# Spread gathers, narrow bias rows and a new instruction order in an 8-core transformer block

## The edit

Three things. The eight gathers of the ffn weights are no longer issued in one block: each is a job of its own and waits for an exponential, five exponentials apart from the 24th before the last stage. The two bias rows are no longer made of full-width operations on 128 x 1024: the biases are loaded as columns (128 x 2 x 8), split into three bf16 parts by five small operations, and written by six transfers into rows 0 to 2 of a zeroed tile; this begins once output unit O of tile 3 is done, not tile 7. And the scheduler gets longer landing times, other urgencies, paces and idle terms, which moves the order on all engines.

```diff
-LANDS = {"token": 4.8, "feature": 2.6, "zrow": 1.7, "zout": 1.4, "zback": 3.2, "turn": 2.0, "store": 2.4, "resid": 3.8}
+LANDS = {"token": 8.1, "feature": 3.2, "zrow": 5.5, "zout": 1.5, "zback": 5.0, "turn": 5.3, "store": 4.4,
+         "resid": 6.9, "bcol": 3.0}
...
+    first = 2 * BASE[3]
+    for c in range(8):
+        job("pool", "wf", c, ("made", ("K", 7, 7)), ("exp", first - 24 + 5 * c))
+    job("sp", "bcol", 0, ("made", ("O", 3, 1)))
+    job("pool", "biasrow", 0, ("made", ("O", 3, 1)))
+    job("pool", "biasrow", 1, ("bcol", 0), ("biasrow", 0))
+    job("sp", "brow", 0, ("biasrow", 1))
...
-URGENT = {"ycopy": 1.7, "evict": 3.1, "exp": -1.1, "mask": 7.4, "bound": 7.6, "cmax": 3.9, "croot": 11.9,
...
-PACE = [1.162, 1.073, 1.016, 0.992]
-IDLE = [-0.1, 0.01, 0.01, -0.0]
+URGENT = {"ycopy": 1.7, "evict": 2.1, "exp": -3.5, "mask": 10.8, "bound": 5.8, "cmax": 2.8, "croot": 8.9,
...
+PACE = [0.684, 1.071, 1.027, 0.993]
+IDLE = [-0.07, 0.13, 0.08, 0.09]
...
-            G.tensor_copy(out=row[:], in_=b[:]).then_inc(s_brow, 1)
-            G.wait_ge(s_brow, n + 1)
-            G.tensor_tensor(out=rest[:], in0=b[:], in1=row[:], op=ALU.subtract).then_inc(s_brow, 1)
...
+        def bias_ground():
+            G.wait_ge(s_unit, UNIT_N["O", 3, 1])
+            G.memset(brow[:], 0.0).then_inc(s_bpart, 1)
+            G.memset(bsel[:], 0.0).then_inc(s_bpart, 1)
+            G.wait_ge(s_bpart, 2)
+            G.memset(bsel[0:3, :], 1.0).then_inc(s_bpart, 1)
+
+        def bias_parts():
+
+            G.wait_ge(s_bcol, 32)
+            G.tensor_copy(out=bpart[:, 0], in_=bcol[:]).then_inc(s_bpart, 1)
+            for j in range(1, 3):
+                G.wait_ge(s_bpart, 2 * j + 2)
+                G.tensor_tensor(out=bcol[:], in0=bcol[:], in1=bpart[:, j - 1], op=ALU.subtract).then_inc(s_bpart, 1)
+                G.wait_ge(s_bpart, 2 * j + 3)
+                G.tensor_copy(out=bpart[:, j], in_=bcol[:]).then_inc(s_bpart, 1)
...
                 G.wait_ge(s_sel, 8)
                 G.wait_ge(s_unit, UNIT_N["K", 7, 7])
-                for c in range(8):
-                    G.indirect_dma_start(out=wfb[:, c, :], out_offset=None, in_=wf_d,
-                                         in_offset=IndirectOffsetOnAxis(gcol[:, c:c + 1], 0)
-                                         ).then_inc(s_wf[c], 16)
+                G.wait_ge(s_exp, 2 * BASE[3] - 23 + 5 * key)
+                G.indirect_dma_start(out=wfb[:, key, :], out_offset=None, in_=wf_d,
+                                     in_offset=IndirectOffsetOnAxis(gcol[:, key:key + 1], 0)
+                                     ).then_inc(s_wf[key], 16)
...
+                S.dma_start(out=bcol[:, 0, :], in_=bp_d[0].rearrange("(p f) -> p f", p=128)).then_inc(s_bcol, 16)
+                S.wait_ge(s_bf, 16)
+                S.dma_start(out=bcol[:, 1, :], in_=bfb[0:1, :]).then_inc(s_bcol, 16)
...
+                S.wait_ge(s_bpart, 8)
+                for i in range(2):
+                    for j in range(3):
+                        S.dma_start(out=brow[j:j + 1, i, :], in_=bpart[:, j, i, :]).then_inc(s_brow, 16)
```

More of the change, by code:

```diff
@@ L205, in job_us @@
             "x1root": 0.9, "ln3": 0.74, "turn": 1.25, "fadd": 0.6, "fstat": 1.51, "froot": 0.9, "final": 1.34,
-            "finish": 0.68, "store": 0.4, "resid": 0.4, "ones": 0.2, "load": 0.6}[kind]
-LANDS = {"token": 4.8, "feature": 2.6, "zrow": 1.7, "zout": 1.4, "zback": 3.2, "turn": 2.0, "store": 2.4, "resid": 3.8}
+            "finish": 0.68, "store": 0.4, "resid": 0.4, "ones": 0.2, "load": 0.6, "wf": 1.0, "bcol": 0.9,
+            "biasrow": 2.0, "brow": 3.0}[kind]
+LANDS = {"token": 8.1, "feature": 3.2, "zrow": 5.5, "zout": 1.5, "zback": 5.0, "turn": 5.3, "store": 4.4,
+         "resid": 6.9, "bcol": 3.0}
 LAG = {"pe": 0.37, "dve": 0.3, "act": 0.26, "pool": 0.17, "sp": 0.2}
@@ L381, in jobs_of @@
     return jobs, lead, fills, attention
-URGENT = {"ycopy": 1.7, "evict": 3.1, "exp": -1.1, "mask": 7.4, "bound": 7.6, "cmax": 3.9, "croot": 11.9,
[L385 to L389, removed]
-PACE = [1.162, 1.073, 1.016, 0.992]
-IDLE = [-0.1, 0.01, 0.01, -0.0]
+URGENT = {"ycopy": 1.7, "evict": 2.1, "exp": -3.5, "mask": 10.8, "bound": 5.8, "cmax": 2.8, "croot": 8.9,
+          "negc": -8.0, "zrow": 0.2, "zinv": 1.2, "zout": 18.8, "zback": 10.5, "rstd": 0.5, "final": 1.5,
+          "fadd": -8.0, "store": -0.2, "zstat": -2.4, "x1": -3.9, "resid": 15.7, "stats": -0.8, "weights": 9.5,
+          "turn": 2.8, "x1root": -9.9, "ln3": -4.3, "finish": -0.9, "zroot": -10.9, "zadd": 2.7, "xstat": 9.5,
+          "ones": -14.1, "square": 0.1, "feature": 3.4, "fstat": 4.3, "apply": 2.2, "ynorm": -0.3, "froot": -3.8,
+          "norm": 1.2, "token": 0.4, "load": -1.0, "brow": -3.1, "wf": -2.4, "bcol": -0.2, "biasrow": 5.4}
+PACE = [0.684, 1.071, 1.027, 0.993]
+IDLE = [-0.07, 0.13, 0.08, 0.09]
 SWITCH = 0.1
@@ L516, in make_order @@
         sp.append((at + last_at[j] + 1.2, "tailstore", s))
-    row_at = landed["ycopy", 29] + 1.0
-    for i in range(3):
-        pool.append((row_at + 9.0 * i, "biasrow", i))
     pool.append((-400.0, "load", 0))
@@ L522, in make_order @@
     pool.append((landed["made", ("Q", 3, 7)] + 0.5, "wp", 0))
-    pool.append((landed["made", ("K", 7, 7)] + 0.5, "wf", 0))
     pool.append((landed["made", ("V", 7, 2, 1)] + 0.5, "bf", 0))
@@ L561 @@
 FADD_N = numbers(DVE_Q, "fadd")
-BROWS = 16
 def build_nc():
@@ L667, in build_nc @@
     ln3T = [over("ln3Ta", [128, 8, 128], BF16, "bvb", 2048), ln3Tb]
-    brow = [over(f"brow{i}", [128, C], BF16, "QY", 2048 * i) for i in range(2)]
+    brow = over("brow", [128, 2, C], BF16, "QY")
     bsel = over("bsel", [128, 128], BF16, "QY", 4096)
     tst = over("tst", [128, 4, 64], F32, "QY", 4608)
-    brest = [over(f"brest{i}", [128, C], F32, "QY", 8192 + 4096 * i) for i in range(2)]
+    bcol = over("bcol", [128, 2, 8], F32, "QY", 5632)
+    bpart = over("bpart", [128, 3, 2, 8], BF16, "QY", 5696)
     ln3t = [ln3, over("ln3t", [128, C], BF16, "wvb", 8192)]
@@ L756, in build_nc @@
     s_done = sem("s_done")
+    s_bcol = sem("s_bcol")
+    s_bpart = sem("s_bpart")
     s_brow = sem("s_brow")
@@ L990, in tail_begin @@
             bank = tail_ps[s - 12][:, eh, :]
-            PE.matmul(bank, bsel[:], brow[0][:, 512 * eh:512 * eh + 512], start=True, stop=False)
+            PE.matmul(bank, bsel[:], brow[:, 0, 512 * eh:512 * eh + 512], start=True, stop=False)
             for c in range(7):
@@ L1001, in tail_o @@
             if s == 12:
-                PE.wait_ge(s_brow, BROWS)
+                PE.wait_ge(s_brow, 96)
                 PE.wait_ge(s_ynorm, 62)
@@ L1028, in tail_f @@
                 bank = tail_ps[s - 12][:, eh, :]
-                PE.matmul(bank, bsel[:], brow[1][:, 512 * eh:512 * eh + 512], start=True, stop=False)
+                PE.matmul(bank, bsel[:], brow[:, 1, 512 * eh:512 * eh + 512], start=True, stop=False)
                 for c in range(8):
@@ L1606, in pool_engine @@
                 mask(key)
+            elif kind == "biasrow" and key == 0:
+                bias_ground()
             elif kind == "biasrow":
[L1608 to L1611, removed]
+                bias_parts()
             elif kind == "wp":
@@ L1681, in sync_engine @@
                 S.dma_start(out=zb[:], in_=zscr_d[key].partition_broadcast(64)).then_inc(s_zback, 16)
+            elif kind == "bcol":
+                S.wait_ge(s_unit, UNIT_N["O", 3, 1])
+                S.dma_start(out=bcol[:, 0, :], in_=bp_d[0].rearrange("(p f) -> p f", p=128)).then_inc(s_bcol, 16)
+                S.wait_ge(s_bf, 16)
+                S.dma_start(out=bcol[:, 1, :], in_=bfb[0:1, :]).then_inc(s_bcol, 16)
+            elif kind == "brow":
+                S.wait_ge(s_bpart, 8)
+                for i in range(2):
+                    for j in range(3):
+                        S.dma_start(out=brow[j:j + 1, i, :], in_=bpart[:, j, i, :]).then_inc(s_brow, 16)
             elif kind == "biases":
```

## The computation

```python
def _layernorm(x, eps=1e-5):
    m = jnp.mean(x, axis=-1, keepdims=True)
    v = jnp.var(x, axis=-1, keepdims=True)
    return (x - m) / jnp.sqrt(v + eps)

def attn(x, Wq, bq, Wk, bk, Wv, bv, Wp, bp):      # H = 16, D = 64
    q, k, v = heads(x @ Wq + bq), heads(x @ Wk + bk), heads(x @ Wv + bv)
    att = jnp.einsum('bhtd,bhsd->bhts', q, k) / math.sqrt(D)
    att = jnp.where(mask == 0, -jnp.inf, att)     # causal, and no key with s % 4 == 3
    y = jnp.einsum('bhts,bhsd->bhtd', softmax(att), v)
    return y.transpose(0, 2, 1, 3).reshape(B, T, C) @ Wp + bp

def ffn(x, W, b, logits, u):                      # 8 matrices W
    idx = jnp.argmax(log_softmax(logits) - jnp.log(-jnp.log(u)))
    return jnp.einsum('btd,de->bte', x, W[idx]) + b[idx]

x = x + _layernorm(attn(_layernorm(x), ...))
x = x + _layernorm(ffn(_layernorm(x), ...))
```

## The kernel as it stood

| | before |
|---|---|
| median time | 769.08 us |
| profiled execution's own time | 769.03 us |
| its span | 767.9 us |
| spans of the 8 cores | 756.5 to 767.9 us |
| PE busy | 667.5 us (87%) |
| ACT busy | 501.6 us (65%) |
| DVE busy | 442.7 us (58%) |
| GpSimd busy | 202.9 us (26%) |
| chain that ended last | PE 51%, DMA 14%, DVE 13%, issue 8%, ACT 6%, POOL 5% |

### Profiler output for the unedited kernel

One profiled execution on the slowest core, in us unless ns is written; L12 is line 12 of the kernel. 1 busy time (PEld: TensorE's weight loads), 2 busy tenths in 40 slices (PEclk: granted clock), 3 DMA queues, 4 the chain that ended last, 5 costly groups with the idle time before them and its releaser, 6 DMA issues.

```text
span 767.9 us, 17474 instructions; the slowest of 8 cores (756.5 to 767.9 us)
## 1 busy us (share of the span) xinstructions
PE 667.5 (87%) x5691; PEld 354.6 (46%) x5691; DVE 442.7 (58%) x744; ACT 501.6 (65%) x568; POOL 202.9 (26%) x369
## 2 busy tenths in 40 slices
PE   1678999899789899989999969989999989779955
PEld 1333534344445465545555634445555545335422
DVE  4537277886585454443433323377767777667596
ACT  3342433233358787879888957788789879568146
POOL 1114032432243141202121141221233233651200
PEclk9989999999999999999999988999999999899978
DMA  9997489764281220314300061513222322214224
GB/s 196 204 176 146 64 166 208 174 191 85 83 153 57 43 71 15 62 25 67 74 15 16 16 101 25 180 41 86 74 80 84 84 80 74 84 44 87 92 83 137
DMA packets 81221, 71.88 MB, mean 94 GB/s; under 512 B 60528, under 2 KB 66928, under 8 KB 81136
## 3 DMA queue, kind: packets, MB, share of 16 engines
q1 hardware_dynamic: 71936, 59.36, 30.6%
q0 software_dynamic: 8832, 11.14, 9.7%
q10 hardware_dynamic: 368, 0.27, 0.1%
HBM read 60.66 MB, written 8.52 MB: 90 GB/s over the span
## 4 chain that ended last, share of the span: by engine, by line
PE 51%; DMA 14%; DVE 13%; issue 8%; ACT 6%; POOL 5%; SPq 1%; another core or an unknown queue 1%; DVEq 0%; ACTq 0%; POOLq 0%
PE pj L861 18%; PE yab L981 16%; PE pj L906 9%; PE sps L929 6%; ACT Pr L1412 5%; DMA zr<-yev 4%; DMA zb<-zscr 3%; DMA wkb<-wk 3%; DMA zscr<-zi 2%; DVE yev L1174 2%; POOL Pr L1550 2%; PE sps L931 1%; DVE lnst L1060 1%; DVE lnst L1061 1%
## 5 line engine op out<-in xcount | busy, mean ns | idle before, releaser
L1412 ACT ACTIVATE Pr<-sps,negc 128x1024 bf16<-128x1024 f32 (+1 forms) x416 | 428.8, 1082 | 126.8 <-PE sps L931 113.3
L981 PE MATMUL yab<-Pr,Vsb 64*65 64x512 bf16 (+3 forms) x1900 | 266.3, 346 | 11.4 <-DVE yev L1174 5.7
L1550 POOL TENSOR_TENSOR Pr<-Pr,mk_sb 128x172 bf16<-128x172 bf16 x192 | 103.9, 559 | 239.4 <-ACT Pr L1412 238.2
L981 PEld LDWEIGHTS yab<-Pr,Vsb 64*65 64x65 bf16 x1900 | 116.7, 108 | 105.7 <-issue 56.5
L929 PE MATMUL sps<-QY,Ksb 64*128 64x512 bf16 (+2 forms) x480 | 154.0, 343 | 3.5 <-ACT Pr L1412 1.4
L931 PE MATMUL sps<-QY,Ksb 64*128 64x512 bf16 (+2 forms) x480 | 154.6, 344 | 0.0
L1184 DVE TENSOR_TENSOR QY<-yev,zb 64x512 bf16<-64x512 f32 x64 | 46.8, 732 | 59.5 <-DMA zb<-zscr 58.5
L929 PEld LDWEIGHTS sps<-QY,Ksb 64*128 64x128 bf16 x480 | 44.6, 94 | 47.5 <-issue 21.2
L861 PE MATMUL pj<-wpb,QY 64*128 64x512 bf16 x384 | 57.4, 384 | 9.0 <-DVE ff L1239 6.1
L1174 DVE COPY yev<-yab 65x1024 f32<-65x1024 f32 x32 | 38.9, 1217 | 22.9 <-PE yab L981 22.7
L1390 ACT ACTIVATE Ksb<-pj,bkc 128x384 bf16<-128x384 f32 x40 | 23.2, 580 | 42.2 <-PE pj L906 36.4
(11 more groups left out here) (176 smaller groups left out, 833.7 us busy)
## 6 DMA issues: line engine op xcount, KB each, us to landing
xin<-xkv SPq DMA_DIRECT2D x21, 512.0 KB, 4.9
xr<-xq SPq DMA_DIRECT2D x16, 512.0 KB, 3.7
zb<-zscr SPq DMA_DIRECT2D x31, 256.0 KB
xin<-xq SPq DMA_DIRECT2D x12, 512.0 KB, 5.4
out<-xr SPq DMA_DIRECT2D x12, 512.0 KB, 2.7
wkb<-wk POOLq DMA_DIRECT2D x4, 512.0 KB, 14.2
wqb<-wq POOLq DMA_DIRECT2D x4, 512.0 KB, 10.2
wvb<-wv POOLq DMA_DIRECT2D x4, 512.0 KB, 7.6
```

Of the source, the lines that this page charges most:

```text
L981: mm = PE.matmul(yab[0:65, 512 * hd + n0:512 * hd + n0 + w], Vsb[64 * row:64 * row + 64, c, 65 * h:65 * h + 65], Pr[64 * row:64 * row + 64 ...
L1412: A.activation(out=Pr[:, s % 4, :, 0:wide], in_=sps[s % 2][:, :, 0:wide], func=AF.Exp, bias=negc[:, k:k + 1], scale=0.125).then_inc(s_exp, 1)
L1550: op = G.tensor_tensor(out=view, in0=view, in1=mk[:, j:j + 1, :].broadcast_to([128, 2, BAND]), op=ALU.mult)
```

## Measured

The edit saved 2.8% of the run time.

The kernel after takes 749.16 us (median of 4 runs, 745.76 to 751.36), against 769.16 us for the kernel before (median of 4 runs, 767.36 to 774.93): a ratio of 0.9724, 95% interval 0.9659 to 0.9788. That is 20 us less; the forecast was 759 us, 10 us less. The profiled execution took 745.76 us, its span is 744.6 us, and the eight cores end at 734.7 to 744.6 us.

A forecast was written before the change was run, and what follows sets the result against it. The prediction took PE to bound the kernel's middle, busy 667.5 of 767.9 us, with its idle time to be won. Its sum was 769 - 5 (gathers) - 4 (bias rows) - 1 (order) = 759 us, range 748 to 770.

The forecast's parts named there:

- 4 us for the bias rows: Around 652 to 679 us, full-width GpSimd operations delay layer-norm roots; half of PE's longest zf and ff waits credited, 4 us.
- 1 us for the new order: Everything else laid out anew with longer landing times, pace and urgencies; no row prices it, 1 us gained, very uncertain.
- 5 us for the gathers: Eight back-to-back gathers, 448.1 to 456.8 us, hold GpSimd while it owes masks and roots; spreading them takes 5 us off.
- The way to be slower: New first-stage pace lets projections trail attention; PE waits some 15 us at stage borders, ending near 775 us; slower 0.17.

## Looking back

### Why the direction was right and the size half of it

The kernel after takes 749.16 us where 759 were forecast, from 769.16. The prices of its three parts below are each the difference of two kernels that differ in that part alone, in shares of the time of the kernel before (769 us):

| part | alone in the kernel before | others already there |
|---|---|---|
| new bias rows | -1.3% (10 us) | -1.3% with gathers and order, -1.2% with the gathers |
| landing times and urgencies (whole new order in the last column) | -0.7% (6 us) | -0.8% with the bias rows, -1.6% with gathers or with both |
| gathers apart | +0.1% (0) | +0.2% with the bias rows, -0.7% with bias rows and order |

The ratios have intervals of 0.3 to 1% either way, so single entries are rough: the last figure of the gathers row (0.7%, give or take 0.7) is not clear of nothing by itself. That the bias rows come out at 1.2 to 1.3% three times, and the gathers near zero in the old order, is what the account rests on.

What failed in the prediction is the size of two terms: 4 us for the bias rows, which measured 10, and 1 us for the new order, which measured 6 by itself and 12 with the rest of the change in place. Its third term, 5 us for the gathers, is near what they bring in the new order, but not by the mechanism named; that agreement is luck.

1. **The main cause is the bias rows, about 10 of the 20 us, whatever else is in.** Put in alone they took the kernel to 0.9869 of its time (760.72 us); taken out of the kernel after they put it back to 756.60 us. The prediction named the mechanism, full-width work on GpSimd with the roots of the layer norms behind it, and was right in it; it allowed 4 us. The term was mis-sized: it took half of PE's two longest waits, 4.6 us for the output projection's sum (zf) and 3.9 us for the dense layer's (ff). Both lie between 660 and 690 us, where DVE waits 4.9 and 3.2 us for roots that stand behind the rows, and both went whole, with the slower work behind them: with the new rows alone, the two copies of y out of PSUM that enclose the old rows came 28.0 us apart on the median core instead of 39.9, by 7.8 us less idle time of PE and 4.1 us less time for the same 240 matmuls. The granted clock over that stretch was 0.87 before and 1.00 then, a mean between the two levels 1.2 and 2.4 GHz: PE stood, and a part of the work behind that ran at the lower level. Taken out of the kernel after, the rows show the same: 36.0 us between the two copies instead of 25.6. The wait and its echo are one price.

   The old rows reached DVE by a second way that the prediction did not have. In the kernel before, some of DVE's operations ran longer beside them: the normalisation of y took 1.80 us in the median (2.50 at most) where its usual median is 0.68, the layer norm's scaling 1.55 for 0.81, some 4.3 us in all on each core; the copies out of PSUM and the statistics did not. No run here tells this share from that of the roots.

   The cost of the old rows goes by elements along the partition, not by partitions: in the kernel before, brest took 2.14 us on 128 x 1024 for one bias and 2.13 us on 64 x 1024. Eight columns a bias, 16 together, take 0.22 us. The Trainium skill, GPSIMD Engine Reference, section "Elementwise — side-by-side cycle accounting", gives 4497 ns for a `tensor_tensor` add of N = 2048 fp32. Half of that, an estimate of 2.2 us for N = 1024, agrees with the 2.13 us of the trace.

2. **The new order is worth 6 us by itself, and 12 us where the gathers are apart; the prediction counted 1.** It said that no row prices the order. None did outright, but two pointed at it: in the kernel before, DVE stands 58.5 us for the broadcast row zb and 40.4 us for the row zr, and its queue goes in order, so all that lies behind stands too. With the longer landing times and the urgencies fitted to them, and nothing else, these fell to 21.7 and 5.9 us, the first stage (DVE's eighth copy of y out of PSUM, median core) ended at 211.0 instead of 220.9 us, and the kernel took 0.9927 of its time. The idle time of DVE is no price, though. In the second stage DVE's waits for zb fell from 18.3 to 0.5 us on the mean core, and PE's idle time only from 7.7 to 5.5. In the first, where the 10 us were gained, zb held DVE for 1.7 us both times; there the waits for zr fell from 9.9 to 0.4 us, and PE's idle time up to the eighth copy from 42 to 37 us. A part of the rest is work put off: 829 of the fill matmuls lie before that copy instead of 847. That the waits for zr are what made the stage longer is argued from this; no run changed them alone.

3. **The way to be slower came in part, and not from the pace.** The prediction feared that the pace of 0.684 lets projections fall behind attention, so that PE waits some 15 us at the stage borders. PE does wait at the border behind the second stage: on each core 4.7 to 7.6 us, once, for a bound of the next scores (nqm) on DVE, and the first two copies of y behind that border come 25 us apart in the kernel after and 18 in the kernel before. On core 0, DVE stood there 6.75 us for the row zb, with nqm behind it. That takes back 6 to 7 of the 10 us of the first stage. But the same wait, 5.3 to 8.7 us, stands in the kernel that has the new landing times and urgencies and the old pace, and there the first stage ends at 211.0 us, against 210.5 with the new pace: it comes from the tables, and the pace moves the first stage's end by nothing that shows.

4. **The gathers: the gain that was seen is real, and in the old order it is given back.** The prediction took 5 us off for masks and roots that stand behind the block on GpSimd. That holds for some 3 us on the spot: with the gathers apart and GpSimd held for 9.84 us at the same place, two copies of y that enclose it came 22.3 us apart on the median core, and 19.4 without the hold; in the order of the kernel after, the undisturbed cores pay nothing for the block (19.6 us, against 20.3 with the gathers apart). In the whole time neither shows: the kernel took 1.0062 of the time of before with the hold and 1.0047 without. What the block does besides is to stop PE and ACT for up to 8.4 us at a time with no release that the profile names, on all four cores of one die and on none of the other; which die it is changes. These waits are in all five traces with the block and in none of the six without. They end with counts that PE's own matmuls raise. On each of the 20 stopped cores, four to eight such counts come more than 1 us and up to 9.0 us after the recorded end of the last matmul that raises them, where the median is 14 ns; on the other 68 cores of the eleven traces one core has any over 1 us (1.3 us). Since the ends of matmuls are modelled, this does not tell a late count from a late matmul.

   Yet the kernel is no faster without the block in the old order (1.0012): the gathers that come later move while the residual rows and the bias broadcast land, a row of 4 KB that took 4.5 to 7.2 us at that place takes 6.1 to 9.9, DVE stands for it, and PE waits 2.8 to 7.3 us for zf, on the eight cores, where it waited 0.5 to 2.7. In the new order, which plans such rows later, PE waits at most 0.7 us for zf there. What the block costs in that order is read inside one execution: the cores of the stopped die fell from 2.1 us ahead of the others to 7.4 us behind, and stayed there to the end; the whole kernel took 751.82 us with the block, 0.7% more. The Trainium skill, DMA: Bandwidth & Descriptors, section "Issuing engines are not separate DMA queues", says that transfers of all issuing engines end up on the same 16 DMA engines and interleave there; the slow 4 KB row, issued by SyncE while GpSimd's gathers moved, fits that.

5. **The sum.** 10 us of the bias rows, 6 of the order and some 5 of gathers and order together make about the measured 20. The predicted 10 was one right mechanism at less than half of its size, one term that holds only together with another, and one that was not read.

What stays open: why PE's counts come late during the block of gathers, and why one die takes it and the other doesn't.

### What to carry to other kernels

Price a block on an in-order queue by the time between two marks around it with and without the block; where only the trace before is at hand, count the waits that it causes whole, and the slower work behind them too. In a kernel whose queues are ordered ahead of time, look for an engine that stands long at the head of its queue for a transfer: a landing time that is too short in the plan can show there. Its length is no price (18.3 us of such waits in one stage went with 2.2 us of PE's idle time), but the landing times can decide whether moving another transfer pays, so test a moved transfer with the order that was made for it. Small data in a wide layout were cheaper here turned into columns and sent back by DMA (0.22 us an operation) than worked on as rows (2.13 us).

### What was not expected of the hardware

A block of eight indirect gathers (2.1 MB together in the trace's packets) stops PE and ACT while neither waits for GpSimd, on the cores of one die only: in the kernel before, PE of core 5 stood from 455.5 to 460.1 us, that of core 4 for 3.0 us and those of cores 6 and 7 for up to 8.0 and 7.2 us at a time, and cores 0 to 3 show no such wait. In the kernel after with the block put back it was again four cores of one die, 26.6 to 31.1 us between two copies of y, against 19.6 us on each of the other four. What comes late there, by up to 9.0 us, are counts of PE's own matmuls. A transfer of 4 KB that lands in 2.0 us in the median took up to 9.9 us in a crowd. And full-width operations on GpSimd went with DVE operations of 1.80 us in the median that otherwise take 0.68.
